# Attention with the second exponential made once per unit instead of once per two units

## The diff under test

ScalarE makes the second exponential after each unit's two reads, for that unit alone: 2 heads x 448 = 896 elements, strided in the pair's tile. There are 300 of them in place of 150, and each waits for its own unit's first read. In the units of tile 14 the read of q now comes behind it, where it stood ahead of it. VectorE's clamp and multiply stay one instruction for a pair; the multiply waits for a doubled count.

```diff
@@ -2172,12 +2172,12 @@
                             nc.scalar.activation(out, two, ACT.Relu, bias=ten[:, 0:1], scale=D ** -0.5).then_inc(s_read, 1)
                         else:
                             nc.scalar.activation(out, two, ACT.Exp, scale=D ** -0.5).then_inc(s_read, 1)
+                    if not both_by_dve(pair):
+                        act.wait_ge(s_read, n + 1)
+                        bounded = weights(pair)[:, 0:2, U % 2, :]
+                        nc.scalar.activation(bounded, bounded, ACT.Exp, bias=ten[:, 1:2]).then_inc(s_ex, 1)
                     if t == PROJECT_AT and r + 1 < ROUNDS:
                         read_q(act, r + 1)
-                    if U % 2 and not both_by_dve(pair):
-                        act.wait_ge(s_read, n + 1)
-                        bounded = weights(pair)[:, 0:2, :, :]
-                        nc.scalar.activation(bounded, bounded, ACT.Exp, bias=ten[:, 1:2]).then_inc(s_ex, 1)
                     if t == SUMS_AT and r:
                         copy_sums(act, r - 1)
                 copy_sums(act, ROUNDS - 1)
@@ -2202,7 +2202,7 @@
                     dve.wait_ge(s_cl, pair + 1)
                     if not both_by_dve(pair):
-                        dve.wait_ge(s_ex, bounded_by_act(pair) + 1)
+                        dve.wait_ge(s_ex, 2 * bounded_by_act(pair) + 2)
```

## The program it belongs to

```python
score = jnp.einsum('ehd,ehd->eh', q[edge_dst], k[edge_src])
score = jnp.clip(score / math.sqrt(HD), -10.0, 10.0)
smax = jax.ops.segment_max(score, edge_dst, num_segments=n)
ex = jnp.exp(score - smax[edge_dst])
den = jax.ops.segment_sum(ex, edge_dst, num_segments=n)
alpha = ex / den[edge_dst]
wv = jax.ops.segment_sum(alpha[:, :, None] * v[edge_src], edge_dst, num_segments=n).reshape(n, C)
```

## Baseline

| | us |
|---|---|
| median of 3 runs | 3556.65 |
| lowest and highest | 3555.07, 3565.91 |
| the profiled execution | 3564.36 |
| its span | 3562.6 |
| TensorE busy in the span | 2981.2 (84%) |
| VectorE busy | 2691.6 (76%) |
| ScalarE busy | 2193.1 (62%) |
| second exponentials (L2180) on `weights` | 112 x 1.791 |

### Its profile

The page is one execution under the profiler, slowest core; times in us unless marked ns, Lnnn a source line. Parts: engine busy times, 40 slices in busy tenths (PEclk is TensorE's granted clock), DMA queues, the critical chain, the costliest instruction groups (busy, mean ns, idle before and its releaser), DMA issues. The chain is left out here.

```text
span 3562.6 us, 43426 instructions
## 1 busy us (share of the span) xinstructions
PE 2981.2 (84%) x15472; PEld 1559.2 (44%) x15474; DVE 2691.6 (76%) x2829; ACT 2193.1 (62%) x2911; POOL 326.8 (9%) x448
## 2 busy tenths in 40 slices
PE   3225777888888888899859969999999999979998
PEld 2212333333333333688759842222222222257775
DVE  8888998899999998354443258889889998944333
ACT  3101378899999998111123358888989898824432
POOL 0000000010111111000035400110110011000000
PEclk9557999999999999899979989999999999989998
DMA  2000245344443443444176553322322333210000
GB/s 57 0 0 12 81 161 204 105 116 116 116 116 109 115 116 93 166 136 151 52 196 211 170 201 100 89 86 89 92 86 89 89 92 89 76 65 23 8 8 14
DMA packets 200194, 346.82 MB, mean 97 GB/s; under 512 B 36897, under 2 KB 134415, under 8 KB 200010
## 3 DMA queue, kind: packets, MB, share of 16 engines
q1 hardware_dynamic: 185130, 316.29, 28.7%
q0 software_dynamic: 14880, 28.07, 2.6%
HBM read 275.92 MB, written 61.88 MB: 95 GB/s over the span
## 5 line engine op out<-in xcount | busy, mean ns | idle before, releaser
L935 PE MATMUL acc<-weights_then_messages,messages 128*64 128x400 f32 x3200 | 608.0, 513 | 93.9 <-DVE weights_then_messages L1009 66.7
L2051 PE MATMUL acc<-weights,keys_and_values 128*64 128x448 f32 x2096 | 452.5, 553 | 11.9 <-ACT sums_and_parts L2062 10.0
L935 PEld LDWEIGHTS acc<-weights_then_messages,messages 128*64 128x64 f32 x3200 | 206.6, 137 | 491.8 <-issue 210.9
L1009 DVE SCALAR_TENSOR_TENSOR weights_then_messages<-rho,kappa,counts 128x800 f32<-128x800 f32 x400 | 412.9, 1071 | 4.8 <-PE acc L935 4.4
L2038 PE MATMUL scores<-q,keys_and_values 32*128 32x448 f32 x2800 | 365.2, 591 | 33.0 <-ACT weights L2172 21.0
L957 ACT ACTIVATE weights_then_messages<-rho,wx 128x800 f32<-128x800 f32 x400 | 362.1, 954 | 26.0 <-DVE weights_then_messages L1014 16.9
L1014 DVE TENSOR_TENSOR weights_then_messages<-weights_then_messages,counts 128x1600 f32<-128x1600 f32 x200 | 362.7, 1813 | 5.1 <-ACT weights_then_messages L962 5.1
L962 ACT ACTIVATE weights_then_messages<-weights_then_messages,kappa 128x800 f32<-128x800 f32 x400 | 360.8, 951 | 0.0
L2209 DVE SCALAR_TENSOR_TENSOR weights<-weights,x 128x3584 f32<-128x3584 f32 x75 | 291.9, 3892 | 35.2 <-ACT weights L2180 31.0
L663 PE MATMUL acc<-weights_then_messages 128*128 128x400 bf16 x1024 | 232.1, 359 | 85.3 <-DVE weights_then_messages L681 44.8
L1355 PE MATMUL acc<-weights_then_messages,weights 128*128 128x257 f32 x1250 | 278.8, 383 | 17.8 <-DVE weights L1201 14.0
(11 more groups left out here) (381 smaller groups left out, 4252.5 us busy)
## 6 DMA issues: line engine op xcount, KB each, us to landing
counts<-edge_counts SPq DMA_DIRECT2D x200, 400.0 KB, 3.2
x<-edge_counts SPq DMA_DIRECT2D x264, 224.0 KB, 2.7
edge_counts<-counts_out SPq DMA_DIRECT2D x40, 1000.0 KB, 4.2
counts<-edge_counts SPq DMA_DIRECT2D x24, 1600.0 KB, 7.0
w_first<-in_L_ffn_W_dram SPq DMA_DIRECT2D x57, 512.0 KB, 3.9
counts<-edge_counts SPq DMA_DIRECT2D x86, 224.0 KB, 2.6
w_second<-in_L_ffn_W_dram SPq DMA_DIRECT2D x8, 512.0 KB, 8.0
y<-sums POOLq DMA_DIRECT2D x32, 100.0 KB, 2.6
```

Of the source, the lines that this page charges most:

```text
L935: ins = nc.tensor.matmul(acc[64 * o:64 * o + 64, p, h, 0:CH], msg[:, t, r % 2 * Q + q, :], w[:, T % WR, q, half(h)], start=(t == 0), stop= ...
L1009: nc.vector.scalar_tensor_tensor(out=w[:, T % WR, q, :], in0=rho[:, r % 2, q, :], scalar=kap[:, t, j:j + 1], in1=cbuf[:, T % CR, :], op0=A ...
L2051: ins = nc.tensor.matmul(acc[64 * e:64 * e + 64, p, 0:CA], msg[:, t, r % KF * 2 + p, D * e:D * e + 2 * D], weights(U // 2)[:, 2 * p + e, U ...
```

## Measured

The edit saved 1.0% of the run time.

The changed kernel takes 3523.8 us (median of four runs, 3514.7 to 3525.9) against 3559.0 before (the three runs of the table ahead and a fourth). That is 35.2 us less by the medians. The ratio is 0.9896, with an interval of 0.9884 to 0.9907, which is 33 to 41 us less. The prediction was 3522.6. Its profiled execution took 3514.65 us, the fastest of the four.

The account below looks back on a forecast made before the run. No engine bounds the stage in the mean; one 1.79 us exponential per pair makes TensorE and ScalarE wait in turn. -33.3 - 1.8 + 1 for residues gives -34, so the median 3556.65 becomes 3522.6 us; range 3511 to 3541.

Parts of the forecast that it names:

- The wait: TensorE's score groups waiting for ScalarE's first read: 28.6 us in 102 places plus 4.7 us go, together 33.3 us.
- seventh pairs: Every seventh pair, bounded by VectorE alone with no second exponential on ScalarE: 0.19 us x 25 = 4.7 us saved.
- reading q behind a half exponential: ScalarE's read of the projected q, now behind a half exponential: costed at nothing, up to 12 us without cover.
- The half exponential: ScalarE's second exponential on 896 elements: lasts 1.04 us and occupies 0.93, so a unit takes ScalarE 2.63 us.
- The slack: Time ScalarE's read may lag before TensorE's next score group has to wait: 0.49 us.
- VectorE: Its multiply follows the clamp by 0.04 us instead of 0.61; seven pairs take 35.5 us against TensorE's 36.7.
- The rival in which VectorE is next: VectorE bounds next and nothing is won, time stays 3557, chance 0.05; a lesser form gives 3537, chance 0.03.
- The copies: ScalarE's copies of the sums at tile 4 of a round, now behind a half exponential: net -1.8 us.
- two opposite halves of the sum: At tile 4's copies: -4.5 us where a full exponential stood ahead, +2.7 us where none had.
- ScalarE's busy time: ScalarE's busy time in the attention stage was to rise by 45 us.
- The rival that ends slower: ScalarE becomes the bound, each half exponential stalling or paying its full fixed cost: 3579 to 3600 us, chance 0.05.
- the turning point: Half-exponential duration at which the gain is gone: 1.16 us (occupancy 1.05), or some 1.19 with 0.49 us per seven pairs.

Follow-up runs that it names:

- the kernel with one more activation: The changed kernel with one more ScalarE activation of 2 elements behind each of the 300 half exponentials: 3557.0 us.
- the late multiply: The changed kernel, but VectorE's multiply also waits until the next unit's first read is done: 3521.9 us, ratio 0.9895.
- every third pair in its hands: The changed kernel with the copies of the sums ahead of the half exponential, and VectorE bounding every third pair alone instead of every seventh: 3509.5 us.
- the kernel without a seventh pair: The changed kernel with BOTH_EVERY = 1000 instead of 7, so all 175 pairs get half exponentials: 3519.7 us, ratio 0.9895.
- the kernel with both edits: The changed kernel with the copies of the sums ahead of the half exponential and all 175 pairs getting half exponentials: 3518.3 us, ratio 0.9899.

## Afterwards

### Why the prediction was right

**The wait (-33.3).** Right in mechanism and size. I summed what the intervals between score groups have above 2.617 us: 77.0 before, 41.6 after. The projections have 22.1 in both. Outside them and the copies' place it was 36.6 and is 4.7 (the filling of the stage, mostly), so 31.9 went there, and a few of the 0.28 us waits went beside the copies. Behind the first ten intervals the 31.9 are 31.2. They were 100 intervals of 0.28 and 19 of 0.18 too much; the prediction had counted 25 of the latter, but four seventh pairs stand at the copies or a projection. The projections' 22.1 also show that reading q behind a half exponential costs nothing, as costed.

**The half exponential (1.04, occupying 0.93).** Right where ScalarE was not late: 1.04, and 0.93 to 0.94. Its mean over the stage is 1.09, and the profile's test of "1.03 to 1.05" failed for that reason: see below. ScalarE's unit is 2.64 us, not 2.63. The slack hid it, as the kernel with one more activation shows from the other side.

**VectorE.** Right: 0.03 to 0.04 between clamp and multiply, and no wait of TensorE's matmul queue for weights. That its wait was worth nothing by itself is shown by the late multiply. The rival in which VectorE is next fell; with every third pair in its hands it was still idle for 32 of 958 us.

**The copies (-1.8).** Their place (three intervals in each round) cost 18.3 us before and 14.7 after: -3.6. In that are the waits beside them, and 1.6 us of one round in which TensorE's clock had fallen to its lower level (0.98 granted in that hundred us); neither had been counted here. The two opposite halves of the sum are there: 1.89 became 1.3 where a full block had stood, and where none had, 0.99 became 1.24 to 1.36 in four rounds and 0.29 became 1.2 in a fifth. With the wait, it is 35.5 us against the forecast 35.1. That they meet so closely is luck: 2.2 of the 35.5 are the round at the lower clock and a shorter filling (0.6), which are no terms of the sum. Without them it is 33.2, two less than forecast.

**ScalarE's busy time.** Wrong. The prediction said +45 us, which adds up durations (300 x 1.04 - 150 x 1.79 = 43.5), while the view counts overlapping time once. It is +14 (899.4 against 885.2). The prediction's own occupancies would have given 27, less the 0.11 per pair by which the last read used to run on into idle time (150 x 0.11 = 16), an estimate of 11. Nothing in the sum hung on it.

**The rival that ends slower** needed an occupancy of over 1.05 for a half. The trace gives 0.94, and the kernel with one more activation shows the turning point: at 0.94 + 0.19 = 1.13 per unit the whole gain is gone (3557 against 3556). Its stage is even 3.0 us longer than before. The prediction had put the turning point at a duration of some 1.19, an occupancy of 1.08, some 0.04 too early.

**The time.** 3522.6 against 3523.8. That the two are 1.2 us apart is luck as well: measured again, the same kernel took 3516.1 against 3558.0, 41.9 us less and not 35.2, with a stage of the same length. What the forecast was about is the stage, and there it was 1.4 to 2 us too long (968.6 against 967.2 and 966.6). The rest lies around the stage, where the kernels are the same.

### What to carry over

Two engines that feed each other through a short ring can both have idle time in the mean and still be held up, as here, by the longest block that one of them does between two hand-overs. Read the start-to-start intervals of the hand-over, not the busy shares: alternating 2.61 and 2.89 says both what is lost and how much the even pace would give. Splitting the block is worth its fixed cost as long as each piece fits into the slack; put whatever else that engine does behind what the other one waits for.

### What the runs showed of the hardware

When ScalarE has no idle time, the recorded durations grow with the same work. In the kernel without a seventh pair, the half exponential is 1.04 us in the first unit after a wait (at 2553.09 us), 1.09 three units later and 1.16 another five units later:

```profile
2560.95 1.09 ACT L2178 ACTIVATE weights<-weights,plus_minus_clip 128x896 f32<-128x896 f32 x1
...
2574.05 1.16 ACT L2178 ACTIVATE weights<-weights,plus_minus_clip 128x896 f32<-128x896 f32 x1
```

The starts stay 2.62 apart, and the ends drift away from them by 0.014 us per unit. It is the ends that TensorE follows. This shows in the kernel with both edits, where each score group waits for the read before it. Here are two first reads, seven units apart, and the score group behind each of them, from the timelines of ScalarE and of TensorE:

```profile
2481.04 1.24 ACT L2172 ACTIVATE weights<-scores,plus_minus_clip 128x896 f32<-128x896 f32 x1
...
2499.39 1.34 ACT L2172 ACTIVATE weights<-scores,plus_minus_clip 128x896 f32<-128x896 f32 x1
...
2482.33 1.03 PE L2038 MATMUL scores<-q,keys_and_values 32*128 32x448 f32 x8
...
2500.78 1.03 PE L2038 MATMUL scores<-q,keys_and_values 32*128 32x448 f32 x8
```

The starts of the reads are 18.35 us apart (2.62 per unit), their ends (2482.28 and 2500.73) and the score groups 18.45 (2.64 per unit), each score group 0.05 behind its read's end. What the recorded start marks is not shown. So a mean of 1.09 for the half exponential doesn't say that it became dearer; the pace and the slack are to be read from the ends.

An activation of two elements took 0.29 us after idle time and moved the next start by 0.19: that is the price of one more instruction on ScalarE here.
